# First phase of a graph layer rebuilt: first block in halves, small inputs merged, products by chunks, tile 0 finished before tile 1

**Profiler page.** The page is one execution under the profiler, slowest core; times in us unless marked ns, Lnnn a source line. Parts: engine busy times, 40 slices in busy tenths (PEclk is TensorE's granted clock), DMA queues, the critical chain, the costliest instruction groups (busy, mean ns, idle before and its releaser), DMA issues.

```text
span 258.9 us, 2948 instructions
## 1 busy us (share of the span) xinstructions
PE 227.2 (88%) x1078; PEld 191.1 (74%) x1078; DVE 170.6 (66%) x320; ACT 61.3 (24%) x67; POOL 108.8 (42%) x115
## 2 busy tenths in 40 slices
PE   0599999958999999997899999999999999999400
PEld 0588888847888888886788888888888888767400
DVE  0389999983888035888189967999680270296922
ACT  2697887613002022002004400400400400200000
POOL 1122243598000042001506879798897384014071
PEclk9999999995999999999999999999999999999955
DMA  5988977875499204890360411304101001001210
GB/s 154 327 269 276 299 259 226 253 269 168 139 323 392 71 32 144 289 387 39 100 251 0 133 25 33 119 16 132 25 6 27 13 0 20 0 3 20 40 18 9
DMA packets 16058, 34.35 MB, mean 133 GB/s; under 512 B 3776, under 2 KB 10086, under 8 KB 16048
## 3 DMA queue, kind: packets, MB, share of 16 engines
q1 hardware_dynamic: 14144, 31.75, 36.4%
q0 software_dynamic: 1904, 2.49, 4.8%
HBM read 33.51 MB, written 0.71 MB: 132 GB/s over the span
## 4 chain that ended last, share of the span: by engine, by line
PE 38%; DVE 22%; DMA 21%; issue 10%; POOL 3%; SPq 2%; ACT 2%; POOLq 1%; DVEq 0%
PE ps L298 38%; DMA a_ring<-in_adj 16%; DVE picked L462 6%; DVE b_lo L398 4%; DMA row_vec<-vec_dram 3%; POOL picked L627 2%; DVE b_hi L398 1%; DVE b_scale L349 1%; DVE at_hi L360 1%; DMA picked<-y_dram,top_at 1%; DMA vec_dram<-in_rows 1%; DVE q L368 1%; SPq L191 1%; DVE b_hi L374 1%; POOL at_lo L614 1%
## 5 line engine op out<-in xcount | busy, mean ns | idle before, releaser
L298 PE MATMUL ps<-b_hi,at_hi 128*128 128x512 f32 (+3 forms) x396 | 105.5, 374 | 6.1 <-POOL at_hi L597 2.8
L298 PE MATMUL ps<-b_lo,at_hi 128*128 128x512 f32 (+2 forms) x330 | 90.7, 374 | 0.0
L298 PE MATMUL ps<-b_hi,at_lo 128*128 128x512 f32 (+2 forms) x330 | 89.8, 371 | 0.0
L298 PEld LDWEIGHTS ps<-b_hi,at_hi 128*128 128x128 f32 (+1 forms) x396 | 69.7, 188 | 20.2 <-issue 6.0
L298 PEld LDWEIGHTS ps<-b_lo,at_hi 128*128 128x128 f32 (+1 forms) x330 | 58.6, 188 | 10.9
L298 PEld LDWEIGHTS ps<-b_hi,at_lo 128*128 128x128 f32 (+1 forms) x330 | 58.3, 188 | 10.7
L627 POOL DMA_INDIRECT picked<-y_dram,top_at x44 | 47.2, 1073 | 37.9 <-DVE h L556 15.0
L462 DVE SCALAR_TENSOR_TENSOR picked<-a_ring,row_vec 128x1354 bf16<-128x1354 f32 (+1 forms) x22 | 34.5, 1570 | 24.3 <-DMA row_vec<-vec_dram 11.4
L614 POOL TENSOR_TENSOR at_lo<-at_raw,at_hi 128x768 fp32r<-128x768 f32 x7 | 13.6, 1937 | 68.1 <-ACT at_hi L271 68.1
L265 ACT ACTIVATE q<-ps,d 128x1354 f32<-128x1354 f32 x10 | 13.9, 1392 | 116.2 <-PE ps L298 102.7
L520 DVE TENSOR_TENSOR q<-q,row_vec 128x1354 f32<-128x1354 f32 x10 | 15.8, 1583 | 32.7 <-ACT q L265 26.3
(11 more groups left out here) (66 smaller groups left out, 95.6 us busy)
## 6 DMA issues: line engine op xcount, KB each, us to landing
a_ring<-in_adj SPq DMA_DIRECT2D x27, 677.0 KB, 5.6
at_raw<-in_adj_t SPq DMA_DIRECT2D x7, 768.0 KB
at_raw<-in_adj_t SPq DMA_DIRECT2D x24, 128.0 KB, 4.0
row_vec<-vec_dram SPq DMA_DIRECT2D x3, 677.0 KB, 3.9
a_ring<-in_adj_tail SPq DMA_DIRECT2D x2, 677.0 KB, 4.0
picked<-y_dram,top_at POOLq DMA_INDIRECT x44, 3.2
a_ring<-in_adj SPq DMA_DIRECT2D x1, 391.4 KB
q<-in_xw_t POOLq DMA_DIRECT2D x1, 354.5 KB, 8.0
```

The costliest lines, as they stand in the source:

```text
L298: mm = nc.tensor.matmul(ps[0:w, base + c:base + c + cw], left[:, b, k, 0:w], right[:, k, c:c + cw], start=(k == 0 and n == 0), stop=(k == ...
```

**Old kernel.**

- time, median: 262.37 us
- the profiled execution's span: 258.9 us
- TensorE (PE) busy: 227.2 us (88%)
- VectorE (DVE): 170.6 us (66%)
- ScalarE (ACT): 61.3 us (24%)
- GpSimd (POOL): 108.8 us (42%)
- a row tile of 96 products, in an unbroken stretch: 19.8 us (tile 3, 81.6 to 101.4)
- row tile 2: 22.4 us (59.2 to 81.6)

**Reference program.**

```python
d = 1/sqrt(sum(adj, -1));  S = adj * d[:,None] * d[None,:]     # N = 1354
t = sigmoid(theta)                                              # 2 values
P = I + t[0]*S + t[1]*(S @ S)
S = laplacian(P)                                                # by P's own row sums
S = S * (rank of each row's entries < 4)                        # top 4 of a row stay
y = layernorm(x + (S @ x) @ W.T + b)                            # x is 1354 x 64
```

**Patch.**

- Block 0 of A comes in two halves; ScalarE sums one, VectorE the other, and three chunks of it are scaled by ScalarE, VectorE and ScalarE, each handed to TensorE when ready.
- The first pair of columns, the identity, theta and the mask come in one load.
- x Wᵀ moves behind step 0 and uses both halves of TensorE's rows.
- The pairs' high parts are cast by ScalarE, no longer by VectorE. Pairs hold tiles 0 and 1 only. Tile 2's columns come step by step; tile 3's as a whole-tile load, the first of those.
- After nine steps tile 0 is finished alone, then tile 1.
- ScalarE casts the next tile's columns ahead of evicting a tile.

```diff
             spread(0)
             for n in range(K + RING, K + T):
                 load_a(n)
+            load_at(3)
             load_at(4)
             load_at(5)
             spread(1)
...
-            def load_pair(m, k):
-                if m:
-                    sp.wait_ge(pair_hi[0], k + 1)
-                    sp.wait_ge(pair_lo[0], lows(k))
-                sp.dma_start(at_raw[:, :, k, :], adj_t[m:m + 2, :, k, :].rearrange("b p i -> p b i")
-                             ).then_inc(pair_in[k], 16)
+            def load_pair(k):
+                sp.dma_start(at_flat[:, 256 * k:256 * k + 256], pairs[k]).then_inc(pair_in[k], 16)
+            def load_third(k):
+                if k:
+                    sp.wait_ge(pair_hi, k)
+                    sp.wait_ge(pair_lo, lows(k))
+                sp.dma_start(pair_raw[:, k, 0, :], adj_t[2, :, k, :]).then_inc(third_in[k], 16)
             def load_at(m):
-                sp.wait_ge(lo_tail, m - 3)
+                sp.wait_ge(lo_tail, max(m - 3, 1))
                 sp.dma_start(at_raw[:, m % 2, :, :], adj_t[m]).then_inc(at_in[m % 2], 16)
...
+            sp.dma_start(a_ring[:, 0, 0:HALF], adj[0:128, 0:HALF]).then_inc(half_in[0], 16)
+            sp.dma_start(a_ring[:, 0, HALF:N], adj[0:128, HALF:N]).then_inc(half_in[1], 16)
+            sp.dma_start(keep[:, PICKED - 256:PICKED - 256 + FIRST], first).then_inc(first_in, 16)
+            for k in range(1, RING):
                 load_a(k)
+                load_pair(k)
+                if k == 2:
+                    sp.dma_start(q[:, 0, 0:XW + C], xw_t).then_inc(xw_in, 16)
+            sp.dma_start(tail_ones, tail_diags).then_inc(const_in, 16)
+            for k in range(RING, K + RING):
+                load_a(k)
                 if k < K:
-                    load_pair(0, k)
-                if k >= RING:
-                    load_pair(2, k - RING)
+                    load_pair(k)
+                load_third(k - RING)
...
+            def pair_high(k):
+                act.wait_ge(pair_in[k], 16)
+                nc.scalar.activation(at_hi[:, :, k, :], pair_raw[:, k, :, :], ACT.Copy).then_inc(pair_hi, 1)
...
             for m in range(T - 1):
                 b = m % 2
                 act.wait_ge(tile_done, m + 1)
+                if 3 <= m + 2 < T:
+                    act.wait_ge(at_in[b], 16 * ((m + 1) // 2))
+                    nc.scalar.activation(at_hi[:, b, 0:HEAD, :], at_raw[:, b, 0:HEAD, :], ACT.Copy).then_inc(hi_head, 1)
+                    nc.scalar.activation(at_hi[:, b, HEAD:K, :], at_raw[:, b, HEAD:K, :], ACT.Copy).then_inc(hi_tail, 1)
...
                                      scale=d[:, m:m + 1]).then_inc(evacuated, 1)
                 if m == 3:
                     root(1)
-                if 4 <= m + 2 < T:
-                    act.wait_ge(at_in[b], 16 * (m // 2))
-                    nc.scalar.activation(at_hi[:, b, 0:HEAD, :], at_raw[:, b, 0:HEAD, :], ACT.Copy).then_inc(hi_head, 1)
-                    nc.scalar.activation(at_hi[:, b, HEAD:K, :], at_raw[:, b, HEAD:K, :], ACT.Copy).then_inc(hi_tail, 1)
...
+            pe.wait_ge(first_hi, 1)
+            for n, (ready, chunk) in enumerate([(top_full, CHUNKS[2]), (mid_full, CHUNKS[1]), (bh_ready, CHUNKS[0])]):
+                pe.wait_ge(ready, 1)
+                product(0, 0, at_hi, b_hi, [chunk], start=True)
+            product(1, 0, at_hi, b_hi, start=True)
+            pe.wait_ge(b_ready, 1)
+            pe.wait_ge(pair_lo, 1)
+            low_products(0, 0).then_inc(steps_done, 1)
+            low_products(1, 0)
+            y_products()
+            for k in range(1, KW - 1):
+                pe.wait_ge(pair_hi, k)
+                pe.wait_ge(bh_ready, k + 1)
+                for m in range(2):
+                    product(m, k, at_hi, b_hi)
+                pe.wait_ge(b_ready, k + 1)
+                pe.wait_ge(pair_lo, k + 1)
+                low_products(0, k).then_inc(steps_done, 1)
+                low_products(1, k)
+            for m in range(2):
+                for k in range(KW - 1, K):
+                    if m == 0:
+                        pe.wait_ge(pair_hi, k)
+                        pe.wait_ge(b_ready, k + 1)
+                        pe.wait_ge(pair_lo, lows(k))
+                    mm = product(m, k, at_hi, b_hi, stop=(k == K - 1))
+                    if k < KW:
+                        mm = low_products(m, k)
+                    if k == K - 1:
+                        mm.then_inc(tile_done, 1)
+                    elif m == 0:
+                        mm.then_inc(steps_done, 1)
...
-                elif k + 1 < K:
-                    pair_high(0, k + 1)
...
-                if k >= RING:
-                    pair_high(1, k - RING)
...
+            def third_parts(k):
+                pool.wait_ge(third_in[k], 16)
+                if k < Y:
+                    pool.wait_ge(steps_done, k + 1)
+                else:
+                    pool.wait_ge(tile_done, 1)
+                pool.tensor_copy(at_hi[:, 0, k, :], pair_raw[:, k, 0, :]).then_inc(third_hi, 1)
...
```

More of the change, by code:

```diff
@@ L3, with program @@
 from contextlib import ExitStack
-def program(nc, x, adj, adj_tail, adj_t, xw_t, theta, bias, consts, out):
+def program(nc, x, adj, adj_tail, adj_t, pairs, first, xw_t, bias, tail_diags, out):
     f32, f32r, u32 = mybir.dt.float32, mybir.dt.float32r, mybir.dt.uint32
@@ L43, in program @@
     DIAGS = 128 + 2 * LAST
+    HALF = N // 2
+    Y_SPLIT = T // 2
+    XW = N - 128 * Y_SPLIT
+    PICKED = 768
+    FIRST = 256 + 128 + 4
     HEAD = 6
@@ L57, in program @@
         b_lo = sb("b_lo", [128, KW, N], f32r)
-        at_raw = sb("at_raw", [128, 2, K, 128])
+        at_flat = sb("at_raw", [128, 2 * K * 128])
         at_hi = sb("at_hi", [128, 2, K, 128], f32r)
@@ L63, in program @@
         row_vec = sb("row_vec", [128, N])
-        const_sb = sb("const_sb", [128, DIAGS + 2])
         h = sb("h", [128, T, C])
-        picked = sb("picked", [128, GS, TOP, C])
+        keep = sb("keep", [128, PICKED + 132 + 2 * LAST])
         top = sb("top", [128, T, 8])
@@ L71, in program @@
         rowsum = sb("rowsum", [128, K])
+        half_sum = sb("half_sum", [128, 2])
         rinv_k = sb("rinv_k", [128, K])
@@ L89, in program @@
         part_top = sb("part_top", [128, 8 * len(LAST_CHUNKS)])
[L91 to L96, removed]
+        at_raw = at_flat[:, :].rearrange("p (b k i) -> p b k i", b=2, k=K)
+        pair_raw = at_flat[:, :].rearrange("p (k b i) -> p k b i", k=K, b=2)
+        picked = keep[:, 0:PICKED].rearrange("p (s j c) -> p s j c", s=GS, j=TOP)
+        first_pair = keep[:, PICKED - 256:PICKED].rearrange("p (b i) -> p b i", b=2)
+        ident = keep[:, PICKED:PICKED + 128]
+        th_sb = keep[:, PICKED + 128:PICKED + 130]
+        tail_mask = keep[:, PICKED + 130:PICKED + 132]
+        tail_ones = keep[:, PICKED + 132:PICKED + 132 + 2 * LAST]
+        xt_sb = q[:, 0, 0:XW]
+        wt_sb = q[:, 0, XW:XW + C]
         bias_sb = q[:, 1, C:2 * C]
-        th_sb = q[:, 1, 2 * C:2 * C + 2]
         t0_diags = q[:, 2, 0:DIAGS]
@@ L104, in program @@
         ps = ctx.enter_context(nc.psum_tensor("ps", [128, 8 * BANK], f32))
-        y_ps = ps[:, 2 * SET:2 * SET + T * C]
-        unread = picked[:, :, :, :].rearrange("p s j c -> p (s j c)").bitcast(mybir.dt.bfloat16)[:, 0:N]
+        y_ps = [ps[:, 2 * SET:2 * SET + Y_SPLIT * C], ps[:, 2 * SET + BANK:2 * SET + BANK + (T - Y_SPLIT) * C]]
+        unread = keep[:, 0:PICKED].bitcast(mybir.dt.bfloat16)[:, 0:N]
         y_dram = nc.dram_tensor("y_dram", [N, C], f32, kind="Internal").ap()
@@ L112, in program @@
         a_in = [sem(f"a_in{i}") for i in range(RING)]
+        half_in = [sem(f"half_in{i}") for i in range(2)]
         pair_in = [sem(f"pair_in{k}") for k in range(K)]
+        third_in = [sem(f"third_in{k}") for k in range(K)]
         at_in = [sem(f"at_in{i}") for i in range(2)]
-        th_in, bias_in, x_in, xw_in, const_in = (
-            sem("th_in"), sem("bias_in"), sem("x_in"), sem("xw_in"), sem("const_in"))
+        first_in, bias_in, x_in, xw_in, const_in = (
+            sem("first_in"), sem("bias_in"), sem("x_in"), sem("xw_in"), sem("const_in"))
         y_mm, y_copied, y_out = sem("y_mm"), sem("y_copied"), sem("y_out")
         gate_ready, cleared, t0_ready, h_init = sem("gate_ready"), sem("cleared"), sem("t0_ready"), sem("h_init")
+        half_ready, first_sum, tail_ready = sem("half_ready"), sem("first_sum"), sem("tail_ready")
         rs_ready, rinv_ready, scale_ready = sem("rs_ready"), sem("rinv_ready"), sem("scale_ready")
+        top_full, mid_full = sem("top_full"), sem("mid_full")
         bh_full, bl_full, diag_sum, bh_ready, b_ready = (
             sem("bh_full"), sem("bl_full"), sem("diag_sum"), sem("bh_ready"), sem("b_ready"))
-        pair_hi = [sem(f"pair_hi{r}") for r in range(2)]
-        pair_lo = [sem(f"pair_lo{r}") for r in range(2)]
+        first_hi, pair_hi, pair_lo, third_hi = sem("first_hi"), sem("pair_hi"), sem("pair_lo"), sem("third_hi")
```

(175 more changed lines are left out.)

5 lines of the change are left out of this document (removed).

**Effect.** Run time went up by 1.5%.

The changed kernel takes 266.38 us (median of 4 runs, 265.08 to 267.17) where the kernel before took 262.19 us (4 runs, 261.98 to 262.46). The ratio is 1.0154, 95% interval 1.0121 to 1.0186: slower by 4.2 us, or 1.5%. The profiled execution after spans 264.6 us and took 266.36 us, so a time is about 1.8 us above its span. The span of 258.9 us before belongs to an execution about 1.5 us shorter than the median, so the spans differ by 5.7 us and the medians by 4.2.

A forecast was written before the change was run, and what follows sets the result against it. After about 58 us row tiles on TensorE follow one another, so the end moves with a tile's start. Terms 1.9 + 2.7 - 2.5 = 2.1 us slower; forecast 264.5 us, range 258.5 to 268.5.

The forecast's parts named there:

- The first phase: Up to building B: TensorE's products with A start near 8 us, B ends near 48, tile 2 starts near 53.5.
- The issue of that load: Tile 3's whole-tile load, queued behind the last reload for the first dot products, goes out near 72 us.
- Its landing: Tile 3's load, queued behind about 2 MB of reloads, takes 8 us to land, so it arrives at 80 us.
- Cast, low part and eviction after the landing: Between the landing of tile 3's columns and its start: about 3.3 us, so tile 3 starts near 83.5 us.
- The clock term: In tile 3, after a 10 us stall: the clock drops and costs the 2.7 us that tile 2 paid before.
- The wait of 2.5 us before tile 5: Wait for the low half: casting ahead of the eviction and the square root removes it, saving 2.5 us.
- The sum: Whole kernel: 1.9 us later tile 3 start plus 2.7 clock minus 2.5 removed wait, 2.1 us slower.
- The forecast's own way to the other side: First phase ends 8 us earlier, load lands in 6, tile 3 starts near 79, time 260 us; faster had chance 0.34.

**Why the prediction was right, and which term was too small.**

The main cause: the columns for row tile 3, which came early in pairs, became a whole-tile load at the end of a queue of seven reloads. It went out at 71.2 us and landed at 85.0, TensorE stood for 15.5 us after tile 2, and tile 3 began at 88.0 us instead of 81.6, although the first phase had ended 6.6 us earlier. With that one load moved ahead of the reloads and nothing else changed, the kernel took 249.4 us instead of 266.4.

- The first phase was foreseen to start TensorE near 8 us, to end B near 48 and to start tile 2 near 53.5. Measured: 7.0, 47.7 and 52.6. Right, and worth nothing as long as the load for tile 3 follows later.
- The issue of that load, "near 72", because the last reload ahead of it waits for seven dot products: it went out at 71.2. Right. In the kernel before, the first load behind the seven reloads went out at 78.5.
- Its landing was the term that was too small: 8 us were put down, 13.8 were measured. The estimate took the 2 MB queued ahead as the cost. The row of 13.13 us for a reload had been seen in the profile before, but was read as a crowded queue. It was the 74-row reload at the pace of two of 16 engines: the DMA share fell to 0.13 and the rate to some 54 GB/s from 78 us on, and the kernel before shows the same 0.13 and 54 GB/s between 88 and 90 us. With that reload sent as 64 and 10 rows, tile 3's load landed in 6.6 us and the kernel took 261.0 us.
- Why a 74-row transfer gets two engines: the Trainium skill, page "DMA: Bandwidth & Descriptors", section "Why a DMA increments its semaphore by 16 and not by 1", says that a transfer uses the largest number of engines, 16 at most, that divides the slowest dimension of both its sides. For 74 = 2 x 37 that is 2, and the share of 0.12 to 0.14 (2/16 = 0.125) agrees. For 64 it would be 16 and for 10 it would be 10; no row counts the engines of these two transfers, but the tail did vanish.
- Cast, low part and eviction after the landing were put at 3.3 us and took 2.9 (85.08 to 87.98).
- The clock term was 2.7 us and measured 2.3: the granted clock fell to 0.50 in the wait, and tile 3 took 22.1 us where an unhindered tile takes 19.8. Tile 2 no longer paid for the slow clock, as foreseen.
- The wait of 2.5 us before tile 5 went, as foreseen. The casts for tile 5 now come before the square root (110.27 against 122.39 us). But tile 5 had also slipped to about 130 us, so by these times the wait would have gone without the new order: that is argued, not run. With the load moved ahead, tile 5 starts at 112.6 us and the square root comes at 117.6, so there the new order does spare a wait, by the same reckoning.
- The sum by the measured terms is 6.4 + 2.3 - 2.5 = 6.2 us, near the 5.7 between the spans and the 5.9 by which the last tile's predecessor is evicted later (228.99 against 223.09 us). The medians differ by 4.2, as the profiled execution of before was shorter than its median. The forecast of 264.5 us had the direction and the mechanism; the landing was too short by 5.8 us.
- There was luck in the direction. With only the 74-row reload mended in the changed kernel it took 261.0 us, level with the kernel before (261.8 us; ratio 0.9977, 0.9943 to 1.0012), and the load landed in 6.6 us. So "slower" came true through a slow reload that the forecast did not recognize; its 8 us were taken below the 13.13 us row without a working. The forecast's own way to the other side, a landing in 6 us after a first phase 8 us shorter and a time of 260, lay close to what that run gave.
- That evicting behind the casts made the wait is out: with the eviction put first again, the kernel took 267.0 us, and tile 3 still waited for its columns.

The loss of 4.2 us, then, hides a gain: the changed kernel with tile 3's load moved ahead of the reloads is 12 us faster than the kernel before (249.4 against 261.8). Its trace puts 5.9 us of that to the earlier start of tile 2 (53.2 us against 59.2), 2.6 to tile 2 at the full clock (19.8 us against 22.4) and 2.5 to the wait before tile 5 that is gone: 11.0 of the 11.2 us between the spans of the two profiled executions. Of the 15.5 us of waiting, 9.0 us remain when only the 74-row reload is mended, and none when the load goes out in time. With that reload mended in both kernels the change still costs 4.1 us (261.0 against 256.9), though part of the gain in the 256.9 is unexplained. In the kernel with the load moved ahead the 74-row reload still crawls, from 82 to 87 us at a share of 0.12 to 0.13, and holds up no tile, but not by much: tile 4's half of PSUM came free at 91.6 us and tile 4 started at 92.8.

**What to carry to other kernels.**

When a phase is made shorter, list each load that the next phase needs and what releases its issue: a load that stands in an in-order queue behind work paced by another engine goes out only when that work lets it. Here that was 71.2 us, 1.3 us before the columns were needed. Where the last tile has fewer rows than the others, look at how its transfer lands, and try splitting off the remainder, above all when a transfer that is waited for follows on the same queue: here 64 and 10 rows in place of 74 took 7 us off the landing behind them. A long landing in a trace is to be read with the share of the engines beside it: in these traces it was near 1.0 while the queue was crowded, and near 0.13 while the 74 rows held up the rest.

**What the runs showed of the hardware.**

A load of 768 KB over 128 rows, queued behind a 391 KB transfer of 74 rows, took 13.8 us to land, and 6.6 us when those went as 64 and 10 rows. In the last 7 of the 13.8 us the engines' mean share was 0.12 to 0.14, at about 54 GB/s. The kernel before carried the same transfer: the split took the dot product behind it from 91.39 to 84.79 us.

The clock is not a fixed price of a wait. In the kernel before, waits of 2.8 and 0.8 us around the end of the first phase were followed by a granted clock of 0.50 (1.2 GHz) and products at half speed for some 6 us. In the same kernel with the split reload, waits of 2.0 and 0.9 us there left it at 1.00 (2.4 GHz). Each is one profiled execution.
